# One transpose, one turn and one subtraction moved where attention hands over to the second feed-forward

## Chip, cores and metric

The program runs on the 8 cores of one Trainium2 chip. Each core has a sequence of its own (512 tokens of width 128) and all the weights; the cores do not talk to each other. The metric is the device time, in microseconds, of the slowest core, and the median of several runs is compared.

Engines are called by their trace names: PE (TensorE, matmuls), DVE (VectorE), ACT (ScalarE), POOL (GpSimd), SP (the queue that issues the DMAs).

## What is computed

The reference, cut to what matters (`_layernorm` is over the last axis, without scale):

```python
x = X
x = x + 0.5 * ffn(_layernorm(x), Wg, Wu, Wd)
x = x + attn(_layernorm(x), Wq, ..., gamma, beta, lam)
x = x + 0.5 * ffn(_layernorm(x), Wg, Wu, Wd)

def ffn(x):            # 8 experts of width 512, all summed
    acc = 0
    for wg, wu, wd in experts:
        acc = acc + (silu(x @ wg) * (x @ wu)) @ wd
    return acc

def attn(x):           # 16 heads, two softmaxes a head
    P = softmax(Q1 @ K1.T / 8) - lam * softmax(Q2 @ K2.T / 8)
    Y = concat(P @ V) @ Wo + bo
    Yn = (Y - mean(Y)) * rsqrt(var(Y) + eps) * gamma + beta
    return Yn * 0.2
```

## The kernel before

Every product of a feed-forward is made in three matmuls of a rounded high part and a low part (`three_pass`): high by high, low weight by high data, high weight by low data. So each result that feeds a matmul needs a high part (ACT) and a low part, the difference, on DVE or POOL.

A feed-forward has 32 chunks of 128 hidden columns (`NC`). A chunk is `gate_up` (six matmuls: three into `psG`, three into `psU`), then ACT's silu of `psG` (`gates`), DVE's product with `psU` (`hidden`), the high part (`high_h`) and the low part (`low_h`), and then `down`, three matmuls that add into `psD`. There are two banks of each of `psG` and `psU`, so a chunk's gate matmuls wait until the chunk two earlier has been read.

Between attention and the second feed-forward stands a chain of small steps, and it is cut into two halves of the tokens, A and B (`HALVES`), so that one half's chain runs beside the other's matmuls:

- PE turns a half's rows into place and adds the last two head pairs' projections (`turn_rows`, `project_rows`); that gives the rows of Y in PSUM.
- DVE takes their mean and variance (`output_stats`), POOL raises the variance to the power -1/2 (`norm_scale`), DVE adds the result to x (`output`), takes the statistics of x (`norm_stats`), POOL makes the second power, DVE makes the normalised `z` (`norm_z`).
- PE transposes the two tiles of `z` of the half (`transpose_half`; here called the half's turn), ACT and DVE make `z_hi` and `z_lo`.

The first four chunks of the feed-forward (`HEAD`) are done for each half by itself, as units of 256 columns: four units for half A, four for half B; the other 28 chunks are done for all 512 columns. The units' low parts of half A are POOL's (`low_h` in its block), of half B and later DVE's.

Nothing is scheduled: each engine has a written order, and waits on counters. The last head pair's probabilities come in slots (a head and 128 queries); the last four slots, 60 to 63 (`SPARE_T` is 60), are transposed by `transpose_p` after everything else, 62 and 63 into the banks of `psA[1]`, and ACT copies them to `room` (`copy_p`). `weigh_last(1)`, half B's product with V, needs the copies of 62 and 63. `keep_clock` issues transposes of the identity into `psT` whose results nobody reads; before the change it is called ahead of the first two norms alone, not here.

Of the kernel before, what the change touches and what calls it, by code (L numbers as in the profile page):

```python
# [66 lines left out]
def program(nc, m, ctx, X, Wq, bq, Wk, bk, Wv, bv, Wo, bo, gamma, beta, lam, Wg, Wu, Wd, out):  # L67
# [6 lines left out]
    NC = NE * FC  # L74
# [93 lines left out]
    NORMS = [("z", 0, 0), ("z", 0, 1), ("z", 1, 0), ("z", 1, 1), ("y", 0, 0), ("z", 2, 0), ("y", 0, 1), ("z", 2, 1)]  # L168
# [24 lines left out]
    DOWN = 4  # L193


    IDLE_TURNS = [(26, 4, 4), (22, 3, 7)]
    END_TURNS = (6, 6)

    HEAD = FC
    Z_TURN = 2  # L200

    def unit_half(g):

# [86 lines left out]
    SPARE_T = SLOTS - HALF_SLOTS  # L290
# [121 lines left out]
    @block.gpsimd  # L412
    def _(pool):
        def norm_scale(norm):

            n, at = NORMS.index(norm), tiles[norm[2]]
            pool.wait_ge(var_done, n + 1)
            nc.gpsimd.tensor_tensor(rstd[:, at], var_eps[:, at], minus_half[:, at], ALU.pow).then_inc(rstd_done, 1)

        def split_low(u, k):  # L420
            if u == LATE_U:
                pool.wait_ge(w_hi_dve, k + 1)
            else:
                pool.wait_ge(w_hi_done, 3 * (u if u < LATE_U else u - 1) + k + 1)
            nc.gpsimd.tensor_tensor(w_lo[k][:, u % RING], raw[k][:, u % RING], f32(w_hi[k][:, u % RING]),  # L425
                                    ALU.subtract).then_inc(w_split, 1)

        def split_attention(n, piece):
            source, hi, lo = piece_of(piece)
            pool.wait_ge(a_hi_done, n + 1)  # L430
            if n == len(A_PIECES) - 1:
                pool.wait_ge(h_lo_done, NC)
            nc.gpsimd.tensor_tensor(lo, source, f32(hi), ALU.subtract).then_inc(a_lo_done, 1)

        def feed_forward(f):
            for c in range(NC):
                if (due := split_due(f, c)) is not None:
                    split_low(*due)
                if f == 0 and c - 1 in A_STEP and A_STEP[c - 1][0] != "q":
                    split_attention(A_PIECES.index(A_STEP[c - 1]), A_STEP[c - 1])  # L440

        def mix(i):

            r1, r2 = recips[:, i % E1, 0:1], recips[:, i % E1, 1:2]
            pool.wait_ge(recip_done, i + 1)
            if not mixed_by_vector(i):
                nc.gpsimd.tensor_scalar(e1[:, i % E1], e1[:, i % E1], r1, 1.0, ALU.mult, ALU.mult).then_inc(e1_scaled, 1)  # L447
            if not scaled_by_vector(i):
                nc.gpsimd.tensor_scalar(e2[:, i % E2], e2[:, i % E2], r2, minus_lam[:], ALU.mult, ALU.mult).then_inc(e2_pool, 1)  # L449
            if not mixed_by_vector(i):  # L450
                pool.wait_ge(e1_scaled, pool_mixed(i))
                pool.wait_ge(*e2_scaled(i))
                nc.gpsimd.tensor_tensor(e1[:, i % E1], e1[:, i % E1], e2[:, i % E2], ALU.add).then_inc(probs_pool, 1)  # L453

        def low_h(g):
            at = room_of(g)
            pool.wait_ge(h_hi_done, g + 1)
            nc.gpsimd.tensor_tensor(h_lo[g % NH][:, at], hid[:, g % 2, at], f32(h_hi[g % NH][:, at]), ALU.subtract).then_inc(h_lo_pool, 1)

        nc.gpsimd.memset(ident[:], 0.0).then_inc(ident_done, 1)  # L460
        nc.gpsimd.memset(minus_half[:], -0.5).then_inc(ident_done, 1)
        pool.wait_ge(ident_done, 2)
        nc.gpsimd.affine_select(out=ident[:], in_=ident[:], compare_op=ALU.not_equal, fill=1.0, base=0,
                                pattern=[[-1, P]], channel_multiplier=1).then_inc(ident_done, 1)
        pool.wait_ge(ident_done, 3)
        for norm in NORMS[0:2]:
            norm_scale(norm)
        for k in range(3):
            split_low(1, k)
        feed_forward(0)  # L470
        for norm in NORMS[2:4]:
            norm_scale(norm)
        for i in range(SLOTS + MIX):
            if (past := slot_due(i, MIX)) is not None:
                mix(past)
            if i == LAST_SPLIT:
                split_low(NE, 2)
            if i in LATE_STEP:
                split_low(LATE_U, LATE_STEP[i])
        for norm in (("y", 0, 0), ("z", 2, 0), ("y", 0, 1), ("z", 2, 1)):  # L480
            norm_scale(norm)
        for n in range(HEAD):
            low_h(NC + n)
        feed_forward(1)

# [388 lines left out]
    def _(pe):  # L874
        def keep_clock(turns, room_=psT[:, 0]):

            for _ in range(turns):
                nc.tensor.matmul(room_, ident[:], ident[:], start=True, stop=True, is_transpose=True)  # L878

        def transpose_half(n, half):  # L880
            if n < 2:
                keep_clock(IDLE_TURNS[n][half])
            for j in range(HALF):
                pe.wait_ge(z_done, J * n + half * HALF + j + 1)
                last = nc.tensor.matmul(psH[half][:, j * P:(j + 1) * P], z[:, half * HALF + j], ident[:], start=True, stop=True,
                                        is_transpose=True)
            last.then_inc(zT_done, 1)
# [37 lines left out]
        def second_feed_forward():  # L925
            pe.wait_ge(z_hi_done, HALVES * 2 + 1)
            pe.wait_ge(w_split, lo_count(NE) - 1)
            for n in range(NC + HEAD + DOWN):
                g = NC + n
                if n == HEAD:  # L930
                    pe.wait_ge(z_hi_done, HALVES * 3)
                if n < NC + HEAD:
                    if n >= 2 * HEAD and chunk_of(g) % FC == 0:
                        pe.wait_ge(w_split, lo_count(chunk_of(g) // FC) - 1)
                    gate_up(g, (z_lo_done, HALVES * 2 + n // HEAD + 1) if n in (0, HEAD) else None)
                if n >= DOWN:
                    down(g - DOWN)
                if n == Z_TURN:
                    transpose_half(2, 1)
            for half in range(HALVES):  # L940
                pe.wait_ge(dT_copied, HALVES + half + 1)
                turn_back(half).then_inc(dT_back, 1)
# [63 lines left out]
        def transpose_p(i):  # L1006
            if i >= SPARE_T:
                pe.wait_ge(exp_done, 2 * (SLOTS - 1 + (i - SPARE_T) // 2))
            else:
                wait_copied(i)  # L1010
            pe.wait_ge(*mixed(i))
            for kt in range(J):
                last = nc.tensor.matmul(bank_t(i)[:, kt], e1[:, i % E1, kt * P:(kt + 1) * P], ident[:], start=True, stop=True, is_transpose=True)  # L1013
            last.then_inc(probs_T, 1)
# [25 lines left out]
        def turn_rows(half):  # L1040
            if half == 0:
                pe.wait_ge(y_T_done, 1)
            else:
                wait_copied(SPARE_T)
            for n in range(HALF):
                at = half * HS + n * P
                nc.tensor.matmul(psR[half][:, n], turn_T[:, at:at + P], ident[:], start=n == 0, stop=False, skip_group_check=True)

        def project_rows(g, half):
            pe.wait_ge(o_lo_done, g + (half + 1 if g == LAST else 1))  # L1050
            for n in range(HALF):
                at = slice(half * HS + n * P, half * HS + (n + 1) * P)
                hi, lo = o_hi[:, g % OB, at], o_lo[:, g % OB, at]
                nc.tensor.matmul(psR[half][:, n], hi, wo_hi[:, g], start=False, stop=False, skip_group_check=True)
                nc.tensor.matmul(psR[half][:, n], hi, wo_lo[:, g], start=False, stop=False, skip_group_check=True)
                last = nc.tensor.matmul(psR[half][:, n], lo, wo_hi[:, g], start=False, stop=g == LAST, skip_group_check=True)
            if g == LAST:
                last.then_inc(rows_done, 1)
# [26 lines left out]
        def attention_end():  # L1085
            transpose_p(SPARE_T)
            transpose_p(SPARE_T + 1)
            weigh_last(0)
            turn_rows(0)
            project_rows(LAST - 1, 0)  # L1090
            project_rows(LAST, 0)
            transpose_p(SPARE_T + 2)
            transpose_p(SPARE_T + 3)
            turn_rows(1)
            weigh_last(1)
            project_rows(LAST - 1, 1)
            transpose_half(2, 0)
            project_rows(LAST, 1)
# [35 lines left out]
```

## Time and profile before

| | |
|---|---|
| median of 3 runs | 334.81 us (334.77 to 334.86) |
| the profiled execution's own time | 334.76 us |
| its span on the slowest core (core 2), first to last instruction | 333.0 us |
| spans of the eight cores | 331.3 to 333.0 us |
| mean granted TensorE clock of the eight cores | 0.992 to 0.995 of full |
| busy share of the span | PE 95%, DVE 78%, ACT 78%, POOL 67% |

The span is what the trace covers; some 1.8 us of the time lie around it. The busy shares are means over stages that differ: in the feed-forwards PE is dense, in attention PE, DVE and ACT take turns, and between the two the chain above runs. All rows are of core 2. A granted clock of 1.00 is 2.4 GHz, 0.50 is 1.2 GHz.

### The profile page before, as it was taken

The page shows a single profiled execution, that of the slowest core. Times are in us where ns is not written, and L with a number is a line of the kernel's source. Part 1 is how long each engine was busy: PE and PEld are TensorE (multiplying, and loading weights), DVE is VectorE, ACT ScalarE, POOL GpSimd, SP SyncE. Part 2 cuts the span into 40 slices and gives each one's busy share as a digit, 9 for nine tenths or more (in the row PEclk, how much of TensorE's full clock was granted, in tenths as well). Part 3 has the DMA queues.
Part 4 walks back from the last instruction along what each step waited for, and adds up shares of the span by engine and source line. Part 5 has one row for each costly group of instructions (what it writes and reads, how often), then busy time and mean ns, then how long its engine had stood idle before and what let it go on. Part 6 is the DMA issues. An engine that isn't in the chain of part 4 may idle for free.

```text
span 333.0 us, 5237 instructions; the slowest of 8 cores (331.3 to 333.0 us)
## 1 busy us (share of the span) xinstructions
PE 317.2 (95%) x1653; PEld 216.0 (65%) x1653; DVE 261.4 (78%) x499; ACT 260.4 (78%) x574; POOL 222.0 (67%) x207
## 2 busy tenths in 40 slices
PE   8999999999898999999999999999899699999996
PEld 8688788887455554555554555555467688888884
DVE  3876888886889898899988888988886667666663
ACT  2878888884689987999989899898972467777762
POOL 2535777993199796999998898879951435555510
PEclk9999999999999999999999999999999899999999
DMA  6496655330000020000300000000000003233000
GB/s 169 135 237 168 161 153 162 99 94 3 0 2 2 0 94 3 0 0 2 79 19 0 0 2 1 3 0 0 2 0 4 0 0 96 94 94 95 2 0 32
DMA packets 21533, 16.74 MB, mean 50 GB/s; under 512 B 3289, under 2 KB 17410, under 8 KB 21506
## 3 DMA queue, kind: packets, MB, share of 16 engines
q1 hardware_dynamic: 21506, 16.41, 17.6%
q8 instruction: 13, 0.21, 0.3%
q14 instruction: 14, 0.11, 0.1%
HBM read 16.14 MB, written 0.26 MB: 49 GB/s over the span
## 4 chain that ended last, share of the span: by engine, by line
PE 79%; DVE 13%; ACT 4%; POOL 2%; issue 1%; DVEq 0%; POOLq 0%
PE psA L996 12%; PE psA L35 8%; PE psA L36 8%; PE psA L39 8%; PE psO L1022 8%; PE psT L1013 7%; PE psY L35 5%; PE psY L39 5%; PE psY L36 5%; DVE neg_max L612 4%; PE psM L35 3%; DVE e L619 2%; PE psT L878 2%; PE psM L39 2%; PE psM L36 2%; DVE q_lo L602 1%
## 5 line engine op out<-in xcount | busy, mean ns | idle before, releaser
L612 DVE TENSOR_REDUCE neg_max<-psA 128x1 f32<-128x512 f32 x128 | 81.9, 681 | 10.4 <-PE psA L996 9.9
L809 ACT ACTIVATE e<-psA,neg_max 128x512 f32<-128x512 f32 x128 | 87.2, 695 | 3.2 <-DVE neg_max L612 2.5
L544 DVE TENSOR_TENSOR e<-psA,e 128x512 f32<-128x512 f32 (+1 forms) x68 | 44.8, 659 | 36.5 <-ACT e L747 22.8
L453 POOL TENSOR_TENSOR e<-e 128x512 f32<-128x512 f32 x48 | 63.2, 1318 | 5.6
L747 ACT ACTIVATE e<-psA 128x512 f32<-128x512 f32 (+1 forms) x68 | 39.0, 574 | 26.6 <-PE psA L39 24.6
L447 POOL TENSOR_SCALAR e<-e,recips 128x512 f32<-128x512 f32 x48 | 42.4, 883 | 18.4 <-DVE recips L616 18.3
L816 ACT ACTIVATE room<-psT 128x512 f32<-128x512 f32 x60 | 36.6, 610 | 9.2 <-PE psT L1013 9.0
L425 POOL TENSOR_TENSOR wd_lo<-raw_d,wd_hi 128x512 fp32r<-128x512 f32 x15 | 20.3, 1354 | 30.8 <-ACT wd_hi L731 30.8
L1013 PE MATMUL psT<-ident,e 128*128 128x128 f32 x240 | 39.3, 286 | 0.1
L1013 PEld LDWEIGHTS psT<-ident,e 128*128 128x128 f32 x240 | 25.2, 140 | 21.9 <-issue 20.1
L996 PEld LDWEIGHTS psA<-k_hi,q_hi 64*128 64x128 f32 x128 | 12.0, 183 | 34.2 <-issue 17.8
L425 POOL TENSOR_TENSOR wg_lo<-raw_g,wg_hi 128x512 fp32r<-128x512 f32 x15 | 22.3, 1489 | 16.8 <-ACT wg_hi L731 16.8
L996 PE MATMUL psA<-k_hi,q_hi 64*128 64x512 f32 x128 | 32.0, 496 | 0.3 <-ACT e L809 0.3
L1022 PE MATMUL psO<-room,v_sb 128*64 128x512 f32 x112 | 29.8, 616 | 1.4 <-DVE o_lo L635 1.4
L449 POOL TENSOR_SCALAR e<-e,recips,minus_lam 128x512 f32<-128x512 f32 x39 | 30.8, 789 | 0.2
L809 ACT ACTIVATION_READ_ACCUMULATOR e<-psA,neg_max 128x1 f32 x128 | 27.3, 213 | 0.0
L425 POOL TENSOR_TENSOR wu_lo<-raw_u,wu_hi 128x512 fp32r<-128x512 f32 x15 | 23.6, 1576 | 4.5 <-ACT wu_hi L731 4.5
L753 ACT ACTIVATE k_hi<-e 128x512 fp32r<-128x512 f32 (+1 forms) x42 | 25.4, 604 | 1.3 <-DVE e L544 1.3
L35 PE MATMUL psA<-z_hi,wg_hi 128*128 128x512 f32 (+1 forms) x67 | 26.0, 387 | 0.2 <-POOL wu_lo L425 0.2
L35 PE MATMUL psA<-z_hi,wu_hi 128*128 128x512 f32 (+1 forms) x67 | 25.9, 387 | 0.1
L36 PE MATMUL psA<-z_hi,wg_lo 128*128 128x512 f32 (+1 forms) x67 | 25.8, 385 | 0.0
L36 PE MATMUL psA<-z_hi,wu_lo 128*128 128x512 f32 (+1 forms) x67 | 25.7, 383 | 0.0
(198 smaller groups left out, 736.5 us busy)
## 6 DMA issues: line engine op xcount, KB each, us to landing
raw_g<-in_L_ffn_Wg_dram SPq DMA_DIRECT2D x16, 256.0 KB, 2.8
raw_u<-in_L_ffn_Wu_dram SPq DMA_DIRECT2D x16, 256.0 KB, 3.3
raw_d<-in_L_ffn_Wd_dram SPq DMA_DIRECT2D x16, 256.0 KB, 4.8
room<-in_L_attn_Wq_dram SPq DMA_DIRECT2D x4, 256.0 KB, 6.5
room<-in_L_attn_Wk_dram SPq DMA_DIRECT2D x4, 256.0 KB, 6.8
room<-in_L_attn_Wv_dram SPq DMA_DIRECT2D x2, 256.0 KB, 6.0
room<-in_L_attn_Wo_dram SPq DMA_DIRECT2D x2, 256.0 KB, 6.1
x_a<-in_L_attn_X_dram SPq DMA_DIRECT2D x2, 128.0 KB, 2.6
```

What stands on the lines that cost most here:

```text
L35: nc.tensor.matmul(out, w_hi, m_hi, start=start, stop=False, skip_group_check=same_group)
L36: nc.tensor.matmul(out, w_lo, m_hi, start=False, stop=False, skip_group_check=same_group)
L39: return nc.tensor.matmul(out, w_hi, m_lo, start=False, stop=stop, skip_group_check=same_group)
L425: nc.gpsimd.tensor_tensor(w_lo[k][:, u % RING], raw[k][:, u % RING], f32(w_hi[k][:, u % RING]), ALU.subtract).then_inc(w_split, 1)
L447: nc.gpsimd.tensor_scalar(e1[:, i % E1], e1[:, i % E1], r1, 1.0, ALU.mult, ALU.mult).then_inc(e1_scaled, 1)
L453: nc.gpsimd.tensor_tensor(e1[:, i % E1], e1[:, i % E1], e2[:, i % E2], ALU.add).then_inc(probs_pool, 1)
L544: nc.vector.tensor_tensor(hid[:, g % 2, at], psU[g % 2][:, at], gate[:, g % 2, at], ALU.mult).then_inc(hid_done, 1)
L612: nc.vector.tensor_reduce(neg_max[:, i % E1, n:n + 1], psA[i % 2][:, n], axis=AX_X, op=ALU.max, negate=True).then_inc(max_done, 1)
L809: nc.scalar.activation(e, psA[i % 2][:, n], ACT.Exp, bias=neg_max[:, i % E1, n:n + 1], accum_out=sums[:, i % E1, n:n + 1]).then_inc(exp_do ...
L996: last = nc.tensor.matmul(psA[i % 2][:, softmax], q[rows, n, at], k[rows, n], start=step == 0, stop=step == 2)
L1013: last = nc.tensor.matmul(bank_t(i)[:, kt], e1[:, i % E1, kt * P:(kt + 1) * P], ident[:], start=True, stop=True, is_transpose=True)
L1022: last = nc.tensor.matmul(psO[head * D:(head + 1) * D], v_sb[:, kt, h], probs_kq[:, h % HB, kt], start=(kt == 0), stop=(kt == J - 1))
```

## The change

Three edits. The last slot but one (62) is transposed ahead of half A's row projections and no longer behind them. In the second feed-forward, half B's turn moves behind the fourth gate, its `down` matmuls move up by one place against the gates of half B, and seven identity transposes (`keep_clock`, 4 and 3) are added around the fourth gate. POOL's first low part goes ahead of its last power.

```diff
-    END_TURNS = (6, 6)
+    END_TURNS = (4, 3)
...
-    Z_TURN = 2
...
         for norm in (("y", 0, 0), ("z", 2, 0), ("y", 0, 1), ("z", 2, 1)):
+            if norm == NORMS[-1]:
+                low_h(NC)
             norm_scale(norm)
-        for n in range(HEAD):
+        for n in range(1, HEAD):
             low_h(NC + n)
...
                 g = NC + n
+                if n == HEAD - 1:
+                    keep_clock(END_TURNS[0])
                 if n == HEAD:
+                    keep_clock(END_TURNS[1])
+                    transpose_half(2, 1)
+                    down(NC)
                     pe.wait_ge(z_hi_done, HALVES * 3)
...
-                if n >= DOWN:
+                if HEAD <= n < 2 * HEAD - 1:
+                    down(g - HEAD + 1)
+                elif n >= 2 * HEAD:
                     down(g - DOWN)
-                if n == Z_TURN:
-                    transpose_half(2, 1)
...
             weigh_last(0)
             turn_rows(0)
+            transpose_p(SPARE_T + 2)
             project_rows(LAST - 1, 0)
             project_rows(LAST, 0)
-            transpose_p(SPARE_T + 2)
             transpose_p(SPARE_T + 3)
```

PE at the end of attention, before: `psM` gets half A's product with V, `psY` half A's rows, then slots 62 and 63 (eight transposes of `e1` into `psA1`), then half B's rows in `psT` and its product with V in `psO`.

```order
L1036 MATMUL psM<-room,v_sb 64x256 x8
L1047 MATMUL psY<-ident,turn_T 128x128 x2
L1054 MATMUL psY<-wo_hi,o_hi 128x128
L1055 MATMUL psY<-wo_lo,o_hi 128x128
L1056 MATMUL psY<-wo_hi,o_lo 128x128
...
L1013 MATMUL psA1<-ident,e1 128x128 x8
L1047 MATMUL psT<-ident,turn_T 128x128 x2
L1036 MATMUL psO<-room,v_sb 64x256 x8
```

The same place after the change (lines below the diff's second part stand six lines further down).

```order
L1042 MATMUL psM<-room,v_sb 64x256 x8
L1053 MATMUL psY<-ident,turn_T 128x128 x2
L1019 MATMUL psA1<-ident,e1 128x128 x4
L1060 MATMUL psY<-wo_hi,o_hi 128x128
L1061 MATMUL psY<-wo_lo,o_hi 128x128
L1062 MATMUL psY<-wo_hi,o_lo 128x128
...
L1019 MATMUL psA1<-ident,e1 128x128 x4
L1053 MATMUL psT<-ident,turn_T 128x128 x2
L1042 MATMUL psO<-room,v_sb 64x256 x8
```

Slot 62's four transposes have moved ahead of the twelve projection matmuls of half A; slot 63's four stay behind them.

PE in the second feed-forward, before, from the last matmul of half A's third unit on: half B's turn (`psO`, two transposes), the fourth unit (three into `psA0`, three into `psA1`), half B's first unit, and the first `down` into `psY`.

```order
L39 MATMUL psA1<-z_lo,wu_hi 128x256
L885 MATMUL psO<-ident,z 128x128 x2
L35 MATMUL psA0<-z_hi,wg_hi 128x256
L36 MATMUL psA0<-z_hi,wg_lo 128x256
L39 MATMUL psA0<-z_lo,wg_hi 128x256
L35 MATMUL psA1<-z_hi,wu_hi 128x256
L36 MATMUL psA1<-z_hi,wu_lo 128x256
L39 MATMUL psA1<-z_lo,wu_hi 128x256
...
L35 MATMUL psY<-k_hi,wd_hi 128x256
L36 MATMUL psY<-k_hi,wd_lo 128x256
L39 MATMUL psY<-q_hi,wd_hi 128x256
```

The same place after the change; half B's first unit follows the last row.

```order
L39 MATMUL psA1<-z_lo,wu_hi 128x256
L879 MATMUL psT<-ident 128x128 x4
L35 MATMUL psA0<-z_hi,wg_hi 128x256
L36 MATMUL psA0<-z_hi,wg_lo 128x256
L39 MATMUL psA0<-z_lo,wg_hi 128x256
L35 MATMUL psA1<-z_hi,wu_hi 128x256
L36 MATMUL psA1<-z_hi,wu_lo 128x256
L39 MATMUL psA1<-z_lo,wu_hi 128x256
L879 MATMUL psT<-ident 128x128 x3
L886 MATMUL psO<-ident,z 128x128 x2
L35 MATMUL psY<-k_hi,wd_hi 128x256
L36 MATMUL psY<-k_hi,wd_lo 128x256
```

The fourth unit and the first `down` now stand on either side of half B's turn, ahead of half B's first unit; four and three identity transposes stand ahead of the fourth unit and ahead of the turn.

POOL at the same time, before: the last mix of attention, the four powers (`rstd`) and the low parts of half A's units (`q_hi` and the other names are the tiles that held attention's operands and now hold the low parts).

```order
L453 TENSOR_TENSOR e1<-e1,e2 128x512
L418 TENSOR_TENSOR rstd<-var_eps,minus_half 128x2 x4
L458 TENSOR_TENSOR q_hi<-e1,k_hi 128x256
L458 TENSOR_TENSOR q_hi<-e1,k_lo 128x256
L458 TENSOR_TENSOR q_lo<-e1,k_lo 128x256
```

The same place after the change.

```order
L452 TENSOR_TENSOR e1<-e1,e2 128x512
L417 TENSOR_TENSOR rstd<-var_eps,minus_half 128x2 x3
L457 TENSOR_TENSOR q_hi<-e1,k_hi 128x256
L417 TENSOR_TENSOR rstd<-var_eps,minus_half 128x2
L457 TENSOR_TENSOR q_hi<-e1,k_lo 128x256
```

The first low part stands between the third power and the fourth.

## Rows read from the trace of the kernel before

**Rows 1.** The page's part 4: shares of the chain by engine.

```profile
PE 79%; DVE 13%; ACT 4%; POOL 2%; issue 1%; DVEq 0%; POOLq 0%
```

**Rows 2.** PE in order of time: start, duration, instruction, [idle before, releaser].

```profile
249.41 0.27 PE L1056 MATMUL psY<-wo_hi,o_lo 128*128 128x128 f32 x1
249.56 0.33 PE L1054 MATMUL psY<-wo_hi,o_hi 128*128 128x128 f32 x1
...
250.29 1.06 PE L1013 MATMUL psA<-ident,e 128*128 128x128 f32 x8
251.19 0.61 PE L1047 MATMUL psT<-ident,turn_T 128*128 128x128 f32 x4
252.46 1.95 PE L1036 MATMUL psO<-room,v_sb 128*64 128x256 f32 x16 [0.67 <-ACT room L816]
```

**Rows 3.** DVE in order of time, the chain of both halves.

```profile
250.56 0.50 DVE L497 BATCH_NORM_STATS2 bn<-psY 128x6 f32<-128x128 f32 x2 [1.05 <-PE psY L1056]
...
255.37 0.48 DVE L639 SCALAR_TENSOR_TENSOR o_lo<-psO,bv_s,o_hi 128x256 fp32r<-128x256 f32 x1
...
256.83 0.50 DVE L497 BATCH_NORM_STATS2 bn<-psT 128x6 f32<-128x128 f32 x2
...
260.17 0.42 DVE L544 TENSOR_TENSOR e<-psA,e 128x256 f32<-128x256 f32 x1
261.04 0.99 DVE L509 TENSOR_SCALAR z<-x_a,mv,rstd 128x128 f32<-128x128 f32 x2 [0.44 <-POOL rstd L418]
...
262.86 0.43 DVE L514 TENSOR_TENSOR z_lo<-psO,z_hi 128x256 fp32r<-128x256 f32 x1 [0.50 <-ACT z_hi L741]
```

**Rows 4.** POOL in order of time: last power, first two low parts.

```profile
260.31 0.69 POOL L418 TENSOR_TENSOR rstd<-var_eps,minus_half 128x2 f32<-128x2 f32 x1 [1.73 <-DVE var_eps L504]
260.96 0.73 POOL L458 TENSOR_TENSOR q_hi<-e,k_hi 128x256 fp32r<-128x256 f32 x1
263.21 0.73 POOL L458 TENSOR_TENSOR q_hi<-e,k_lo 128x256 fp32r<-128x256 f32 x1 [1.52 <-ACT k_lo L753]
```

**Rows 5.** DVE lines 509 (z) and 497 (statistics): ns of one, shortest/median/longest.

```profile
L509 DVE TENSOR_SCALAR z<-x_a,mv,rstd x8: 333/344/733, 5.0 to 261.7; 128x128 f32<-128x128 f32 x8
...
L497 DVE BATCH_NORM_STATS2 bn<-x_a x8: 275/286/295, 3.0 to 259.5; 128x6 f32<-128x128 f32 x8
...
L497 DVE BATCH_NORM_STATS2 bn<-psY x2: 281/290/300, 250.6 to 250.8; 128x6 f32<-128x128 f32 x2
```

**Rows 6.** ACT in order of time: first unit's high part, half B's z_hi.

```profile
258.74 0.42 ACT L753 ACTIVATE k_hi<-e 128x256 fp32r<-128x256 f32 x1 [0.35 <-DVE e L544]
...
262.45 0.38 ACT L741 ACTIVATE z_hi<-psO 128x256 fp32r<-128x256 f32 x1 [3.02 <-PE psO L885]
```

**Rows 7.** PE in order of time, around half B's turn and after.

```profile
261.83 0.58 PE L885 MATMUL psO<-ident,z 128*128 128x128 f32 x2 [2.50 <-DVE z L509]
...
263.34 0.48 PE L39 MATMUL psA<-z_lo,wg_hi 128*128 128x256 f32 x1
...
266.82 0.32 PE L35 MATMUL psA<-z_hi,wg_hi 128*128 128x256 f32 x1
...
269.00 0.40 PE L35 MATMUL psA<-z_hi,wg_hi 128*128 128x512 f32 x1
```

**Rows 8.** Stretches: from:to, length, PE busy (instructions), granted clock, DMA share, GB/s.

```profile
79.00:80.00 1.00, 1.00 (x12) 1.00 0.08 16
...
88.00:89.00 1.00, 0.06 (x2) 1.00 0.00 0
...
265.00:266.00 1.00, 1.00 (x7) 0.50 0.00 0
...
270.00:300.00 30.00, 30.00 (x137) 1.00 0.25 79
```

**Rows 9.** PE in order of time: identity transposes ahead of attention, a wait inside it.

```profile
78.40 2.57 PE L878 MATMUL psT<-ident 128*128 128x128 f32 x22
...
89.13 0.50 PE L35 MATMUL psM<-z_hi,wqk_hi 128*128 128x512 f32 x1 [1.07 <-DVE q_lo L602]
```

## Prediction

> **What bounds the kernel now.** I read the chain that ended last first. PE has 79% of it [rows 1], so time is won where PE stands still or runs slowly, and DVE's 13% is where to look for what PE stands still for. Then I read PE in order of time through the stretch that the change touches, then the other engines there, and the granted clock by stretches.
>
> Two things stand out. At the end of attention PE adds half A's projections, and DVE stands idle 1.05 us for them (the row at 250.56, [rows 3]). From there on everything is one chain, DVE and POOL in turn: statistics, power, x, statistics, power, z of half A, then the low part of half B's product at 255.37, half B's rows on PE, statistics at 256.83, and so on to half B's z at 261.04 [rows 3]. What makes half A's projections late makes half B's turn late by as much.
>
> PE meanwhile does three units of half A and then stands idle 2.50 us for half B's z [rows 7]. Soon after it starts again its clock falls: granted 0.50, which is 1.2 GHz, in 265 to 266 [rows 8]. The matmuls show it: from 263.34 to 266.82 there are 16 of 256 columns in 3.48 us, 0.2175 each; from 266.82 to 269.00 there are 18 in 2.18 us, 0.121 each [rows 7]. From then on PE is full (30.00 of 30.00 us from 270 to 300, clock 1.00 [rows 8]), and the rest of the program hangs on it. So I measure the change by one number: when does the first full-width chunk start, at 269.00 before?
>
> **Slot 62 ahead of the projections.** PE's eight transposes of slots 62 and 63 start at 250.29 and the next work at 251.19 [rows 2], so one slot costs 0.45 us, now put in front of half A's rows. The second group of projections waits a little for its low part (the last matmul of the first group starts at 249.41, the next at 249.56, where 0.12 would be the spacing [rows 2]), and that wait, 0.03 to 0.10 with the start after it, is covered now. So half A's rows come 0.35 to 0.45 us later; I take 0.40. In exchange ACT can copy slot 62 earlier, and half B's product, which waited 0.67 us for the copies and started at 252.46 [rows 2], starts some 0.3 us earlier. That is worth nothing: its result is read at 255.37, where DVE comes straight from half A's z without waiting for it [rows 3]. So this edit is a loss: +0.40 on everything down to half B's z.
>
> **The first low part ahead of the last power.** Before, POOL made the last power from 260.31 to 261.00 and then the first low part from 260.96 to 261.69 [rows 4], just while DVE made half B's z. That z shows what it cost: the first of the two took 733 ns, where the median is 344 [rows 5]. Ahead of the power the low part finds POOL idle (1.73 us before 260.31 [rows 4]). Its input is ready at 258.74 + 0.42 = 259.16 [rows 6], with the 0.40 above 259.56; it ends at 260.29, and the power can't start before 260.31 + 0.40 = 260.71. So the power isn't held up, with 0.42 to spare, and z gets its 0.39 back: -0.39. The unknown is what the low part does in its new place, beside the statistics of half B's x. No row shows statistics beside POOL. The bounds are nothing and its whole 0.73. I take nothing: statistics cost the same from PSUM as from SBUF (290 and 286 ns [rows 5]), so they don't look like an operation that is fast only where the memory is free.
>
> That z was stretched by POOL is also what the Trainium skill has in "GPSIMD Engine Reference", in its table of the engine: GpSimd shares its SBUF interfaces with VectorE, to the cost of VectorE's instructions in a two-port mode or with two SBUF inputs. The row of 733 ns agrees; by that rule the statistics, with one SBUF input, are held only if they run in such a mode, which no run here shows.
>
> **The fourth unit ahead of half B's turn.** The turn needs the first z tile, and with +0.40 and -0.39 it can start at 261.84 (261.83 before [rows 7]). Ahead of it on PE now stand four identity transposes (2.57 / 22 = 0.117 each [rows 9], so 0.47), the fourth unit and three more. The first transposes and the unit's gate half fit into the 2.50 us wait. The unit's up half waits for DVE's product, 260.17 + 0.42 + 0.40 = 260.99 [rows 3]; three matmuls of 0.121 and three transposes of 0.117 bring PE to about 261.75. The turn isn't late, with 0.1 to spare; it would cost what it lacks. ACT's silu of the fourth unit gains nothing: on ACT it is still behind half B's z_hi.
>
> After the turn PE does the first `down` at once, and it ends before z_hi does (262.45 + 0.38 = 262.83 [rows 6], moved by +0.01). The first two matmuls of half B's unit then wait in front of the third, which needs z_lo: 262.86 + 0.43 = 263.29, and the matmul was at 263.34 [rows 3, 7]. Now 263.35. So the fourth unit's six matmuls, taken out from between turn and z_lo, were hidden there and bring nothing by themselves. The `down` does: its three matmuls no longer stand behind 263.34.
>
> From 263.34 to 269.00 there were 34 matmuls, 5.66 us. Now 31 are left: 31 x 0.121 = 3.75 at the full clock. One wait is new: the second `down` needs POOL's second low part, which ends at 263.21 + 0.73 = 263.94 [rows 4], and PE is there at 263.35 + 4 x 0.121 = 263.83; with 0.05 for the signal I take 0.17. The later low parts follow within 0.73 us each and are in time by this count. So the full-width chunk starts at 263.35 + 3.75 + 0.17 = 267.27.
>
> **The clock.** This holds only if the clock doesn't fall, and that is the largest term: 16 x (0.2175 - 0.121) = 1.54 us. Before it fell, PE had been idle 2.50 us at a stretch; elsewhere a wait of 1.07 us stands [rows 9] with the clock at 1.00 in 88 to 89, PE busy 0.06 of that us [rows 8]. In the new order the longest wait by my count is the one ahead of the fourth unit's up half, about 0.6 us, and one of 0.9 us ahead of half A's turn, where half B's product now ends earlier. Both are under the 1.07 that the clock has stood. That identity transposes keep it up is shown in 79 to 80: PE did nothing else and the clock is 1.00 [rows 8, 9].
>
> Against it speaks the Trainium skill, "TensorE: Matmul & The Clock Gate", Part 4: transposes don't count as the engine being busy in the way matmuls do, and don't bring the full clock. By that rule the turns would buy nothing and the fall would stay, as in the second case below; the trace disagrees, with 1.00 beside nothing but transposes.
>
> **The sum.** +0.40 (slot 62) - 0.39 (z) - 1.54 (clock) - 0.36 (three matmuls gone from behind z_lo) + 0.17 (second low part) = -1.72 us, and 269.00 - 1.73 by the times. On the profiled execution's 334.76 that is 333.04; the median of before is 0.05 above it, so 333.1. Everything behind the chunk is paced by PE and moves with it.
>
> **The rivals.** (1) As above: 333.1, with 332.8 to 333.5 for the waits of 0.1 to 0.3 that I may have misjudged. 66%.
>
> (2) The clock falls all the same, for one stretch as before, because the turns and the short bursts don't keep it up. For it: all the new work around the turn comes in pieces of 0.3 to 0.7 us between waits. Against: [rows 8, 9]. Then 1.54 comes back: 334.6. 14%.
>
> (3) The low part holds up the statistics. Against: [rows 5]. It shifts half B's z by up to 0.73, of which little is covered: 333.8. 10%.
>
> (4) Slot 62 costs nothing after all, say because the copies matter more than I see: 332.7. 7%.
>
> (5) The other side: the clock falls earlier, in the waits around half A's turn that slot 62's move has made longer, and stays at 1.2 GHz until PE is full again. Then the 31 matmuls take 0.2175 each: 263.35 + 6.74 + 0.17 = 270.26, 1.26 later than before, so 336.1. It decides from 18 low matmuls of the 31 on (there the gain is gone), and at 25 it is slower by 0.2%. For it: the low stretch in the rows does last 16 matmuls. Against: it would have to last longer than any that the rows show. 3%.
>
> **How the numbers follow.** The bound of 0.2%, about what a measurement of this kernel can tell from no change, lies at 334.14 and 335.48. Faster are (1), (3) and (4), 83%; the same is (2), 14%; slower is (5), 3%. The likeliest is (1), 333.1. The range holds (1), (3) and (4) with their unknowns, and stops short of (2): 332.4 to 334.2.
>
> **What would show it.** Half A's statistics at about 250.95 and not 250.56; both z of half B at 0.34 us; no granted clock under 1.00 from 255 to 270; waits on PE of 0.6 us ahead of the fourth unit's up half and under 0.2 ahead of the turn; the first full-width chunk at about 267.3. Wrong it would be by a clock of 0.50 anywhere there, by statistics over 0.3 us each, or by a fourth unit that ends behind half B's z.

## The result, and the profile after

| | before | after |
|---|---|---|
| median of 6 runs on the same chips | 334.79 us | 333.23 us |
| ratio, with its 95% interval | | 0.9958 (0.9944 to 0.9971) |
| profiled execution's own time | 334.76 us | 333.38 us |
| its span on the slowest core (core 2 in both) | 333.0 us | 331.6 us |
| spans of the eight cores | 331.3 to 333.0 us | 329.8 to 331.6 us |

Executions in which the cores of one die or both show a lower granted clock than the others, and which take some per cent longer (such as one of 369.21 us), are left out of the ratio, here and below, and of the medians of the experiments. The ratio stands for 1.4 us of 334.8 (1.0 to 1.9). The prediction was 333.1, a gain of 1.7.

The page of the kernel after, its row of the granted clock in 40 equal slices:

```profile
PEclk9999999999999999999999999999999999999999
```

No slice is below 0.9. To compare the stretch in the two traces, both are counted from the start of half A's product with V on PE, which stood here before:

```profile
246.47 1.95 PE L1036 MATMUL psM<-room,v_sb 128*64 128x256 f32 x16
```

and stands here after, 0.30 us later in this execution by what happened earlier in it. PE of the kernel after, in order of time (line numbers have moved by one at POOL, DVE, ACT and for half B's turn on PE, and by six at the end of attention on PE):

```profile
246.77 1.95 PE L1042 MATMUL psM<-room,v_sb 128*64 128x256 f32 x16
...
249.19 0.60 PE L1019 MATMUL psA<-ident,e 128*128 128x128 f32 x4
...
250.92 0.63 PE L1019 MATMUL psA<-ident,e 128*128 128x128 f32 x4
...
252.66 1.95 PE L1042 MATMUL psO<-room,v_sb 128*64 128x256 f32 x16 [0.67 <-ACT room L817]
...
255.89 0.59 PE L886 MATMUL psM<-ident,z 128*128 128x128 f32 x2 [0.46 <-DVE z L510]
...
261.29 0.39 PE L35 MATMUL psA<-z_hi,wu_hi 128*128 128x256 f32 x1 [0.53 <-DVE e L545]
...
261.75 0.49 PE L879 MATMUL psT<-ident 128*128 128x128 f32 x3
262.08 0.58 PE L886 MATMUL psO<-ident,z 128*128 128x128 f32 x2
...
263.60 0.39 PE L39 MATMUL psA<-z_lo,wg_hi 128*128 128x256 f32 x1
...
267.58 0.40 PE L35 MATMUL psA<-z_hi,wg_hi 128*128 128x512 f32 x1
```

Against [rows 7]: the wait of 2.50 us ahead of half B's turn is gone; one of 0.53 ahead of the fourth unit's up half is left, and one of 0.46 ahead of half A's turn is new. From the matmul that reads z_lo to the first full-width chunk it is 3.98 us, before 5.66. The chunk starts 20.81 us behind half A's product (267.58 - 246.77), before 22.53 (269.00 - 246.47): 1.72 earlier.

DVE of the kernel after:

```profile
251.19 0.50 DVE L498 BATCH_NORM_STATS2 bn<-psY 128x6 f32<-128x128 f32 x2 [1.39 <-PE psY L1062]
...
257.46 0.49 DVE L498 BATCH_NORM_STATS2 bn<-psT 128x6 f32<-128x128 f32 x2
...
259.90 0.49 DVE L498 BATCH_NORM_STATS2 bn<-x_a 128x6 f32<-128x128 f32 x2
...
261.68 0.60 DVE L510 TENSOR_SCALAR z<-x_a,mv,rstd 128x128 f32<-128x128 f32 x2 [0.44 <-POOL rstd L417]
...
263.12 0.42 DVE L515 TENSOR_TENSOR z_lo<-psO,z_hi 128x256 fp32r<-128x256 f32 x1 [0.50 <-ACT z_hi L742]
```

DVE's idle time ahead of half A's statistics has grown from 1.05 to 1.39 us [rows 3]: that is slot 62. Half B's two z take 0.60 and no longer 0.99. ACT of the kernel after, the copies of slots 62 and 63:

```profile
249.89 0.60 ACT L817 ACTIVATE room<-psA 128x512 f32<-128x512 f32 x1 [0.60 <-PE psA L1019]
251.92 0.60 ACT L817 ACTIVATE room<-psA 128x512 f32<-128x512 f32 x1 [1.43 <-PE psA L1019]
```

POOL of the kernel after:

```profile
259.88 0.73 POOL L457 TENSOR_TENSOR q_hi<-e,k_hi 128x256 fp32r<-128x256 f32 x1 [0.66 <-ACT k_hi L754]
260.95 0.69 POOL L417 TENSOR_TENSOR rstd<-var_eps,minus_half 128x2 f32<-128x2 f32 x1 [0.34 <-DVE var_eps L505]
```

The low part runs from 259.88 to 260.61, beside the statistics at 259.90, and these take 0.49 as they do alone; the power waits for the variance, not for the low part. Stretches of 2 us of the kernel after (from:to, length, PE busy, granted clock, DMA):

```profile
260.00:262.00 2.00, 1.47 (x13) 1.00 0.00 0
262.00:264.00 2.00, 1.89 (x13) 1.00 0.00 0
264.00:266.00 2.00, 2.00 (x17) 1.00 0.00 0
```

The clock is 1.00 where it was 0.50 before [rows 8].

### The profile page after: what moved, and what is told of

It reads as the page before. It is cut to its first block, busy times and chain, and to the rows that moved or that the text cites. A ratio compares the mean times of both kernels' runs of the same rounds, so it can differ in the third digit from the quotient of the medians.

```text
span 331.6 us, 5251 instructions; the slowest of 8 cores (329.8 to 331.6 us)
## 1 busy us (share of the span) xinstructions
PE 317.1 (96%) x1660; PEld 214.9 (65%) x1660; DVE 261.1 (79%) x499; ACT 260.7 (79%) x574; POOL 222.0 (67%) x207
## 4 chain that ended last, share of the span: by engine, by line
PE 77%; DVE 14%; ACT 4%; POOL 2%; DMA 1%; issue 1%; SPq 0%; DVEq 0%; POOLq 0%
PE psA L1002 12%; PE psA L35 9%; PE psA L36 8%; PE psA L39 8%; PE psO L1028 8%; PE psT L1019 7%; PE psY L35 5%; PE psY L39 5%; PE psY L36 5%; DVE neg_max L613 4%; PE psM L35 3%; DVE e L620 2%; PE psM L39 2%; PE psM L36 2%; DMA x_a<-in_L_attn_X_dram 1%; DVE q_lo L603 1%
## 5 line engine op out<-in xcount | busy, mean ns | idle before, releaser
L1002 PE MATMUL psA<-k_hi,q_lo 64*128 64x512 f32 x128 | 25.5, 392 | 0.0
```

The source lines that it names most:

```text
L1002: last = nc.tensor.matmul(psA[i % 2][:, softmax], q[rows, n, at], k[rows, n], start=step == 0, stop=step == 2)
```

## The experiments

All are counted from the start of half A's product with V; where the eight cores differ by more than 0.05 us, the spread is given. Half A's statistics, half B's turn and the first full-width chunk are starts.

| kernel | statistics | both z | turn | chunk | clock from 255 to 270 | ratio to before (95%) |
|---|---|---|---|---|---|---|
| before | 4.09 | 0.99 | 15.35 | 22.22 to 22.54 | falls on 8 cores | 1 |
| after | 4.42 | 0.60 | 15.31 | 20.80 | 1.00 on 8 | 0.9958 (0.9944 to 0.9971) |
| e1_slot_back | 4.09 | 0.60 | 14.97 | 20.46 | 1.00 on 8 | 0.9937 (0.9923 to 0.9952) |
| e2_no_turns | 4.42 | 0.60 | 15.30 | 20.79, or 21.66 to 22.13 | falls on 3 cores | 0.9977 (0.9966 to 0.9987) |
| e3_low_back | 4.42 | 0.99 | 15.70 | 21.19 | 1.00 on 8 | 0.9973 (0.9952 to 0.9994) |
| e4_turns_only | 4.09 | 0.99 | 15.36 | 21.02 | 1.00 on 8 | 0.9956 (0.9943 to 0.9970) |
| e5_turns_low | 4.09 | 0.60 | 14.96 | 20.63 | 1.00 on 8 | 0.9945 (0.9931 to 0.9959) |
| e6_down_ahead | 4.09 | 0.60 | 14.97 | 20.07 | 1.00 on 8 | 0.9928 (0.9915 to 0.9941) |
| e7_act_ahead | 4.09 | 1.01 | 14.97 | 20.68 | 1.00 on 8 | 0.9943 (0.9929 to 0.9957) |
| e8_slot_only | 4.42 | 0.99 | 15.69 | 22.58 to 22.80 | falls on 8 | 1.0005 (0.9996 to 1.0014) |

**Slot 62 put back** (e1_slot_back, from the kernel after):

```diff
             turn_rows(0)
-            transpose_p(SPARE_T + 2)
             project_rows(LAST - 1, 0)
             project_rows(LAST, 0)
+            transpose_p(SPARE_T + 2)
```

> The changed kernel with slot 62 put back behind half A's projections. My theory: the slot stands in front of half A's rows and costs 0.33 us there (half A's statistics stand 4.42 us behind the start of half A's product with V, against 4.09 before) and buys nothing, so this kernel takes 332.9 us where the changed one takes 333.2, and the 4.09 is back. Rival: the earlier copy of slot 62 pays for it, since half B's product with V waits for the copies; then this kernel takes 333.2 or up to 0.3 more, and half B's statistics come no earlier than now (10.69 us behind the start of half A's product).

Measured: median 332.69 us, 0.5 us under the kernel after; the ratio's interval overlaps that of the kernel after (0.9923 to 0.9952 against 0.9944 to 0.9971), but the trace does not leave it open: the chunk comes 0.34 earlier on every core. PE and DVE of this kernel on core 6:

```profile
246.04 1.95 PE L1042 MATMUL psM<-room,v_sb 128*64 128x256 f32 x16
...
266.51 0.40 PE L35 MATMUL psA<-z_hi,wg_hi 128*128 128x512 f32 x1
```

```profile
250.13 0.49 DVE L498 BATCH_NORM_STATS2 bn<-psY 128x6 f32<-128x128 f32 x2 [1.05 <-PE psY L1062]
...
256.39 0.50 DVE L498 BATCH_NORM_STATS2 bn<-psT 128x6 f32<-128x128 f32 x2
```

The statistics are back at 4.09 and DVE's idle time at 1.05. Half B's statistics come 10.35 behind half A's product, not 10.69 or later, so the rival is out: the early copy pays for nothing.

**No turns** (e2_no_turns, from the kernel after):

```diff
-    END_TURNS = (4, 3)
+    END_TURNS = (0, 0)
```

> The changed kernel without its seven identity transposes. Theory: the turns are what keeps the clock up. Without them PE waits about 1.0 us ahead of the fourth unit's up half and 0.4 us ahead of half B's turn; the clock falls to 0.50 for a stretch on some cores or all, and the time goes back by up to 1.54 us, to between 334.0 and 334.8. Rival: the order alone does it, because the fourth unit cuts the wait of 2.50 us into pieces under the 1.07 us that the clock has stood elsewhere; then 333.2 and a clock of 1.00 on every core.

Measured: median 334.25 us, inside what the theory gave. In the profiled execution the clock falls on cores 0, 1 and 3 and stays up on the other five. PE of core 1, where it falls, and its stretch from 258 to 270:

```profile
260.88 0.38 PE L35 MATMUL psA<-z_hi,wu_hi 128*128 128x256 f32 x1 [0.97 <-DVE e L545]
...
261.66 0.59 PE L886 MATMUL psO<-ident,z 128*128 128x128 f32 x2 [0.17 <-DVE z L510]
...
268.48 0.40 PE L35 MATMUL psA<-z_hi,wg_hi 128*128 128x512 f32 x1
```

```profile
258.00:270.00 12.00, 10.67 (x63) 0.86 0.00 0
```

and of core 2, where it does not:

```profile
260.61 0.38 PE L35 MATMUL psA<-z_hi,wu_hi 128*128 128x256 f32 x1 [0.98 <-DVE e L545]
...
261.39 0.58 PE L886 MATMUL psO<-ident,z 128*128 128x128 f32 x2 [0.17 <-DVE z L510]
...
266.88 0.40 PE L35 MATMUL psA<-z_hi,wg_hi 128*128 128x512 f32 x1
```

```profile
258.00:270.00 12.00, 10.67 (x67) 1.00 0.00 0
```

The two cores do the same work with the same waits: counted from the start of half A's product, every start on PE agrees within 0.01 us up to 17.05. Then core 1's matmuls slow down and core 2's don't, and core 1's chunk comes 1.34 us later (on cores 0 and 3, 0.87). That both are busy 10.67 of 12.00 us says nothing here, since core 1 finishes fewer matmuls in it (63 against 67). So the order alone leaves the clock up on some cores and not on others, and the time is that of the slowest core. With the seven turns the clock stays at 1.00 on all eight. One execution without the turns took 332.72 us, although two of its cores have mean clocks of 0.995 and 0.992; it has no trace, so what their falls cost is open.

**The low part put back** (e3_low_back, from the kernel after):

```diff
         for norm in (("y", 0, 0), ("z", 2, 0), ("y", 0, 1), ("z", 2, 1)):
-            if norm == NORMS[-1]:
-                low_h(NC)
             norm_scale(norm)
-        for n in range(1, HEAD):
+        for n in range(HEAD):
             low_h(NC + n)
```

> The changed kernel with GpSimd's first low part back behind its last power. Theory: the first of half B's two z takes about 0.73 us again instead of 0.34, half B's turn comes 0.39 us later, and all behind it: 333.6 us, with the clock still at 1.00. Rival: the low part's place doesn't matter, because the turn is held by the fourth unit and the turns ahead of it on PE (0.1 us to spare by the prediction), or the statistics were slowed in its place by as much: 333.2. Third: with the wait ahead of half B's turn longer by 0.39 the clock falls, and the time is over 334.

Measured: 333.46, 333.48, 333.66 and 335.04 us, median 333.57. PE, DVE and POOL on core 7:

```profile
246.66 1.95 PE L1040 MATMUL psM<-room,v_sb 128*64 128x256 f32 x16
...
262.36 0.59 PE L884 MATMUL psO<-ident,z 128*128 128x128 f32 x2 [0.23 <-DVE z L508]
```

```profile
261.56 0.99 DVE L508 TENSOR_SCALAR z<-x_a,mv,rstd 128x128 f32<-128x128 f32 x2 [0.44 <-POOL rstd L417]
```

```profile
261.49 0.73 POOL L457 TENSOR_TENSOR q_hi<-e,k_hi 128x256 fp32r<-128x256 f32 x1
```

The low part lies over the z again and the z take 0.99. The turn comes 0.39 later than in the kernel after and the chunk 0.39 later, on all cores, with the clock up. This is the theory. Why one execution took 335.04 is open, since it has no trace; a fall of the clock it is not, for its eight mean clocks are 0.998 to 1.000.

**Turns alone** (e4_turns_only, from the kernel before):

```diff
                 if n == Z_TURN:
+                    keep_clock(20)
                     transpose_half(2, 1)
```

> The kernel before with one edit: 20 identity transposes ahead of half B's turn, which stands where it stood. They fill 2.3 us of PE's wait of 2.50 us and do nothing else. Theory: identity transposes keep the clock up, so this alone brings the clock's term: 334.8 - 1.54 = 333.3, with 1.00 on every core from 255 to 270. Rival, the rule in the Trainium skill, TensorE: Matmul & The Clock Gate, Part 4, that transposes don't count as the engine being busy: the fall of 3.4 us at 0.50 stays, and the time stays at 334.8.

Measured: median 333.35 us. PE on core 2 and its stretch:

```profile
259.27 2.35 PE L878 MATMUL psT<-ident 128*128 128x128 f32 x20
261.94 0.58 PE L885 MATMUL psO<-ident,z 128*128 128x128 f32 x2 [0.32 <-DVE z L509]
```

```profile
255.00:270.00 15.00, 14.51 (x106) 1.00 0.01 1
```

Twenty transposes whose results nobody reads fill the wait, the turn starts where it did (15.36 against 15.35), nothing else is moved, and the clock stays at 1.00. On core 2 the chunk comes 1.54 us earlier (20.99 against 22.53). So identity transposes keep a clock of 1.00 up, here on all eight cores. The Trainium skill, "TensorE: Matmul & The Clock Gate", Part 4, has it that transposes do not count as the engine being busy in the way matmuls do. This trace does not agree; whether transposes would also raise a clock that has fallen, no run shows. The clock alone brings nearly as much as the whole change (ratios 0.9956 and 0.9958), whose other terms come to 0.22 us at the chunk (21.02 against 20.80).

**Turns and low part, old order** (e5_turns_low, from the kernel before):

```diff
+            if norm == NORMS[-1]:
+                low_h(NC)
             norm_scale(norm)
-        for n in range(HEAD):
+        for n in range(1, HEAD):
             low_h(NC + n)
...
                 if n == Z_TURN:
+                    keep_clock(16)
                     transpose_half(2, 1)
```

> The kernel before with two edits: 16 identity transposes ahead of half B's turn, where it stood, and GpSimd's first low part ahead of its last power. The fourth unit, the down matmuls and slot 62 stay as before. From the start of half A's product with V to the first full-width chunk this was 22.53 us before, 21.02 with turns alone and 20.46 in the changed kernel without slot 62's move. Theory: the low part brings 0.39 on top of the turns, so 20.63 and about 333.0 us, and the order of fourth unit and down matmuls is worth no more than the remaining 0.17. Rival: the order is what counts once the clock is up, and this kernel stays at 21.0 and 333.4.

Measured: median 332.82 us, chunk at 20.63 on every core, as the theory had it. PE on core 2:

```profile
245.39 1.95 PE L1039 MATMUL psM<-room,v_sb 128*64 128x256 f32 x16
...
266.02 0.40 PE L35 MATMUL psA<-z_hi,wg_hi 128*128 128x512 f32 x1
```

Between this kernel and e1_slot_back only the place of the fourth unit and of the `down` matmuls differs (and 16 turns against 7): 20.63 against 20.46. So that edit, the largest in the diff, is worth 0.17 us by the traces; the times (332.82 and 332.69) don't tell the two kernels apart.

**A step further** (e6_down_ahead, from e1_slot_back: ACT's order, POOL's second low part behind the z, and the second `down` ahead of half B's first unit):

```diff
+        pool.wait_ge(z_done, 3 * J)
         for n in range(1, HEAD):
             low_h(NC + n)
...
-                if n == 2:
+                if n == 3:
                     high_z(2, 1)
...
                     down(NC)
+                    down(NC + 1)
                     pe.wait_ge(z_hi_done, HALVES * 3)
...
-                if HEAD <= n < 2 * HEAD - 1:
+                if HEAD < n < 2 * HEAD - 1:
                     down(g - HEAD + 1)
```

> The changed kernel with slot 62 put back and three more steps: ScalarE makes the second unit's high part and the fourth unit's silu ahead of half B's z_hi, where it waits 2.6 us; GpSimd's second low part starts when half B's z are done; and PE does the second down matmuls ahead of half B's first unit. Theory: the 0.17 us that PE waits for the second low part go, and three matmuls leave the stretch behind z_lo, so the full-width chunk comes 0.4 us earlier than with the slot put back (20.1 us behind half A's product with V, against 20.46) and the time is 332.3. Rival: z_lo comes later than PE's earlier work ends anyway and the units of half B are paced by the round over ScalarE, VectorE and GpSimd, so the time is 332.7, as with the slot put back.

Measured: median 332.35 us, chunk at 20.07, 0.39 earlier than e1_slot_back. POOL and PE on core 5:

```profile
261.28 0.73 POOL L457 TENSOR_TENSOR q_hi<-e,k_lo 128x256 fp32r<-128x256 f32 x1 [0.72 <-DVE z L511]
```

```profile
262.06 0.38 PE L35 MATMUL psY<-k_lo,wd_hi 128*128 128x256 f32 x1
...
266.10 0.40 PE L35 MATMUL psA<-z_hi,wg_hi 128*128 128x512 f32 x1
```

From the second `down` on PE has no wait left up to the chunk: 33 matmuls in 4.04 us, 0.122 each. This is the fastest of the kernels tried, 0.72% under before.

**ACT's order alone** (e7_act_ahead, from e1_slot_back):

```diff
-                if n == 2:
+                if n == 3:
                     high_z(2, 1)
```

> The changed kernel with slot 62 put back and ScalarE's order changed alone: the second unit's high part and the fourth unit's silu ahead of half B's z_hi. GpSimd's second low part then starts about when VectorE makes half B's z. Theory: it stretches the z again, as the first low part did before the change (0.73 us for the first), half B's turn comes up to 0.39 us later, less the 0.17 that PE no longer waits: 332.9. Rival: the low part comes late enough to miss the z, and the 0.17 are won: 332.5.

Measured: median 332.83 us, which by time alone can't be told from e1_slot_back. The trace can: the chunk is at 20.68, 0.22 later. DVE and POOL on core 0:

```profile
261.07 1.01 DVE L510 TENSOR_SCALAR z<-x_a,mv,rstd 128x128 f32<-128x128 f32 x2 [0.44 <-POOL rstd L417]
```

```profile
261.21 0.78 POOL L457 TENSOR_TENSOR q_hi<-e,k_lo 128x256 fp32r<-128x256 f32 x1 [0.18 <-ACT k_lo L754]
```

The second low part now lies over the z as the first did before the change, and the two z take 1.01 us. The turn starts at 14.97 all the same, because the first of the two z, which had begun 0.14 us before the low part, takes 347 ns as always; the second takes 753 ns, and z_lo comes 0.42 later. With POOL's wait for the z (e6_down_ahead) the same order pays.

**Slot 62 alone** (e8_slot_only, from the kernel before): the slot's move and nothing else.

```diff
             turn_rows(0)
+            transpose_p(SPARE_T + 2)
             project_rows(LAST - 1, 0)
             project_rows(LAST, 0)
-            transpose_p(SPARE_T + 2)
```

> The kernel before with one edit: slot 62 ahead of half A's projections. Theory: the slot's 0.33 us stand in the chain whatever else is changed, so half A's statistics come 4.42 us behind the start of half A's product with V and not 4.09, and the time is 335.1, with the clock falling as before. Rival: in the kernel before it costs nothing, because the wait of 2.50 us on PE or the low clock behind it hides it: 334.8.

Measured: median 334.96 us, ratio 1.0005 (0.9996 to 1.0014). PE and DVE on core 0:

```profile
246.08 1.95 PE L1036 MATMUL psM<-room,v_sb 128*64 128x256 f32 x16
```

```profile
250.50 0.50 DVE L497 BATCH_NORM_STATS2 bn<-psY 128x6 f32<-128x128 f32 x2 [1.39 <-PE psY L1056]
```

The trace has the 0.33 at the statistics and 0.34 at the turn, as expected. At the chunk the same core comes between 0.04 and 0.54 later than before, 0.27 in the mean, and the time shows some 0.2, which its interval does not tell from nothing: by the time, theory and rival are not told apart. That the low clock hides a part, by covering other matmuls, may be; it was not shown.

## Why the prediction was right, step by step

**Slot 62**: forecast +0.40 from 0.35 to 0.45, measured +0.33 (4.09 to 4.42, [rows 3] against the DVE rows above; the same in e1_slot_back and e8_slot_only). A little under its range, in both its parts: the slot puts the first projection 0.43 us later and not 0.45 (2.35 to 2.78 behind half A's product), and the wait that it covers is 0.10, the upper end of the forecast's 0.03 to 0.10 (from the first projection to the last 1.36 before, 1.26 after). That half B's product would come earlier and be worth nothing was right; it comes 0.10 earlier (5.99 to 5.89) and not 0.3, because the copy of slot 63 starts only 0.37 us after that slot's last transpose, where the copy of slot 62 starts 0.10 after its own. So the wait ahead of half A's turn, forecast at 0.9, is 0.46.

**The low part**: forecast -0.39, and nothing for the statistics beside it. Measured -0.39 in both directions (e4 to e5, after to e3), and the statistics are untouched at 0.49. The prediction had taken nothing for them with the remark that no row showed it; the runs settle it. That the low part in its old place slows z is shown by both; which mode of VectorE it runs in, no run shows.

**The turn**: forecast +0.01 and on time. Measured -0.05 (15.36 to 15.31); the 0.07 less than forecast is slot 62's. PE is not late for it: without the seven identity transposes the turn starts at the same place, behind a wait of 0.17 us for z (e2_no_turns).

**The clock**: forecast -1.54, measured -1.54 by turns alone on core 2 (e4_turns_only), and 1.20 to 1.25 on cores 0, 1, 3 and 4. The size on core 2 was right, and that transposes hold the clock was right. Two arguments beside it were weaker than they looked. The row of transposes with a clock of 1.00, 79 to 80 [rows 8], doesn't show by itself that they hold it: the kernel before has 1.00 also where PE does nothing, and falls only later. Its core 2:

```profile
260.00:261.00 1.00, 0.00 (x0) 1.00 0.00 0
```

It was e4_turns_only that showed it. And the prediction held the clock for safe because every wait would be shorter than 1.07 us. In e2_no_turns the longest wait is 0.97 to 0.98 and the clock falls on three cores. The length of the longest wait does not decide alone; the turns were needed.

**The `down` matmuls**: forecast -0.36 + 0.17 = -0.19, measured -0.17 (e5 to e1), for the whole edit; its two parts were not run apart. That the fourth unit's six matmuls bring nothing by themselves agrees with it.

**The sum**: forecast -1.72 for the chunk on core 2, measured -1.72. The agreement to the last digit is luck: slot 62 cost 0.07 us less than forecast, and from the matmul that reads z_lo to the chunk it took 3.98 and not 3.75 + 0.17 = 3.92. The whole kernel gained 1.4, with an interval (1.0 to 1.9) that holds 1.72. In the two profiled executions it can be followed on core 2: from the chunk to the end it is 64.0 us in both (333.0 - 269.00 and 331.6 - 267.58), as forecast, and the 0.3 that is missing lies ahead of the change, in the later start of half A's product (246.47 and 246.77). That start differs between the cores of one execution by more than that (244.90 to 246.47 before).

The sum was made on one core, and on one of the four that gained most (1.68 to 1.75 on cores 2, 5, 6 and 7). On cores 0, 1, 3 and 4 the chunk stood at 22.22 to 22.28 before and stands at 20.80 now, a gain of 1.4 to 1.5. There the low stretch begins earlier. On core 0, whose turn starts at 260.25, it lies over the turn and the fourth unit too and is over before 264. The matmul that reads z_lo comes 0.72 later there than on core 2 (17.59 against 16.87), but from it on only six matmuls are slow and not 16. Core 0 before the change:

```profile
261.00:262.00 1.00, 1.00 (x6) 0.50 0.00 0
...
264.00:265.00 1.00, 1.00 (x11) 1.00 0.00 0
```

The second case, a clock that falls all the same, did not come with the turns; without them it came on part of the cores (e2_no_turns). The third is out by the statistics of 0.49 us beside the low part, the fourth by e1_slot_back; the fifth, a clock that stays low up to the first full-width chunk, was seen in no run.

## What to carry to other kernels

Where a matmul engine waits for a chain on other engines, the wait may cost less than the low clock behind it: here a wait of 2.5 us that nothing removed could be filled with 20 useless transposes, and that gave 1.5 us. Count an edit by what reads its result next: the transpose that was moved forward made the chain late by 0.33 us, and what it was meant to help, half B's product, came only 0.10 us earlier, with nothing waiting for it. An operation on GpSimd beside one on VectorE has a place where it costs nothing and one where it costs 0.4 us, here 1.4 us apart.

## What the runs showed of the hardware

Two cores with the same instructions and the same waits (0.97 and 0.98 us, 0.17 us), whose starts on PE agree within 0.01 us for the 17 us before, can have different clocks: 1.00 on core 2 and 0.86 as the mean from 258 to 270 on core 1, in one execution of e2_no_turns. Statistics on VectorE are not slowed by a subtraction on GpSimd (0.49 us beside it and alone), while the scaling that makes z is (two take 0.60 us alone, 0.99 to 1.01 beside it). Twenty identity transposes in a wait of 2.5 us keep the granted clock at 1.00 on all eight cores, where it falls to 0.50 on all eight without them (e4_turns_only).
